# Half-wise wait of the y product on the rounded weight, and two reordered small operations, in an adaptive two-layer LoRA/mixture kernel

**Profile.** One profiled execution on the slowest core, in us unless ns is written; L12 is line 12 of the kernel. 1 busy time (PEld: TensorE's weight loads), 2 busy tenths in 40 slices (PEclk: granted clock), 3 DMA queues, 4 the chain that ended last, 5 costly groups with the idle time before them and its releaser, 6 DMA issues.

```text
span 93.6 us, 1702 instructions
## 1 busy us (share of the span) xinstructions
PE 89.4 (95%) x570; PEld 79.8 (85%) x570; DVE 64.0 (68%) x176; ACT 41.2 (44%) x83; POOL 6.4 (7%) x14
## 2 busy tenths in 40 slices
PE   5999999999999999999999999999999999999970
PEld 5998999955765976998899899989989988999960
DVE  0014039696999799998798987799678764368460
ACT  0063234489299784503841780772277014131200
POOL 7400000000003920000000000000000000000000
PEclk9999999999999999999999999999999999999999
DMA  2999999999994699889965920200020020020006
GB/s 27 374 346 312 394 374 418 406 416 422 404 420 179 147 263 375 285 320 280 313 260 127 360 95 0 112 0 0 0 112 7 0 112 0 0 112 4 0 16 208
DMA packets 5854, 18.72 MB, mean 200 GB/s; under 512 B 660, under 2 KB 1940, under 8 KB 4822
## 3 DMA queue, kind: packets, MB, share of 16 engines
q1 hardware_dynamic: 4260, 16.46, 49.0%
q10 hardware_dynamic: 1586, 2.16, 6.4%
HBM read 16.26 MB, written 2.10 MB: 196 GB/s over the span
## 4 chain that ended last, share of the span: by engine, by line
PE 66%; SPq 11%; DMA 9%; DVE 7%; issue 3%; ACT 1%
DMA cond1f<-cond_dram 9%; PE bank L902 8%; PE bank L904 8%; PE bank L903 8%; PE bank L846 5%; PE bank L839 5%; PE bank L896 3%; PE bank L909 3%; SPq L215 3%; DVE cond1l L594 3%; PE bank L849 2%; PE bank L842 2%; SPq L216 2%; PE bank L873 2%; PE bank L872 2%
## 5 line engine op out<-in xcount | busy, mean ns | idle before, releaser
L594 DVE TENSOR_TENSOR cond1l<-cond1f,cond1h 128x1024 fp32r<-128x1024 f32 x12 | 14.5, 1222 | 3.1 <-ACT cond1h L349 3.1
L902 PE MATMUL bank<-mix1h,yTh 128*128 128x256 f32 (+1 forms) x52 | 16.2, 312 | 0.0
L904 PE MATMUL bank<-mix1h,yTl 128*128 128x256 f32 (+1 forms) x52 | 16.1, 309 | 0.0
L903 PE MATMUL bank<-mix1l,yTh 128*128 128x256 f32 (+1 forms) x52 | 16.0, 308 | 0.0
L349 ACT CAST cond1h<-cond1f 128x1024 fp32r<-128x1024 f32 x12 | 12.6, 1050 | 0.4 <-DMA cond1f<-cond_dram 0.4
L400 ACT ACTIVATE ex<-lg,top 128x8 f32<-128x8 f32 x8 | 2.4, 301 | 19.0 <-DVE top L530 19.0
L903 PEld LDWEIGHTS bank<-mix1l,yTh 128*128 128x128 f32 x52 | 9.8, 189 | 0.0
L902 PEld LDWEIGHTS bank<-mix1h,yTh 128*128 128x128 f32 x52 | 9.8, 189 | 0.0
L904 PEld LDWEIGHTS bank<-mix1h,yTl 128*128 128x128 f32 x52 | 9.8, 188 | 0.0
L752 PE MATMUL bank<-left,xT 128*128 128x84 f32 x64 | 8.0, 276 | 0.1
L752 PEld LDWEIGHTS bank<-left,xT 128*128 128x128 f32 x64 | 7.5, 191 | 0.4 <-DMA xT<-xT_dram 0.2
(11 more groups left out here) (109 smaller groups left out, 185.2 us busy)
## 6 DMA issues: line engine op xcount, KB each, us to landing
cond1f<-cond_dram SPq DMA_DIRECT2D x8, 1024.0 KB, 7.7
xT<-xT_dram SPq DMA_DIRECT2D x4, 512.0 KB, 5.7
xn<-xn_dram SPq DMA_DIRECT2D x4, 512.0 KB, 7.7
out_dram<-out_sb ACTq DMA_DIRECT2D x7, 256.0 KB, 2.1
mix1f<-mix_dram SPq DMA_DIRECT2D x1, 784.0 KB, 9.7
head<-head_dram SPq DMA_DIRECT2D x1, 512.0 KB, 4.0
mix1f<-mix_dram SPq DMA_DIRECT2D x1, 512.0 KB, 10.5
head<-head_dram SPq DMA_DIRECT2D x1, 392.0 KB, 3.2
```

The lines of the kernel that those rows point to most:

```text
L594: TT(cond1l[p][:, ks], cond1f[b % 3][:, ks], cond1h[p][:, ks].bitcast(fp32), ALU.subtract).then_inc(cond1_lo, 1)
L902: mm(ps, yTh[b % 2][:, k], h[:, k], start=k == 0, stop=False, skip_group_check=True)
L903: mm(ps, yTh[b % 2][:, k], l[:, k], start=False, stop=False, skip_group_check=True)
L904: return mm(ps, yTl[b % 2][:, k], h[:, k], start=False, stop=k == K - 1, skip_group_check=True)
```

**Starting point.**

| what | value |
|---|---|
| time, median of 3 runs | 95.56 us (95.06 to 97.4) |
| the profiled execution's own time | 95.39 us |
| its span in the trace | 93.6 us |
| TensorE (PE) busy | 89.4 us, 95% |
| VectorE (DVE) busy | 64.0 us, 68% |
| ScalarE (ACT) busy | 41.2 us, 44% |
| granted TensorE clock | 0.999 |

**Computes.**

```python
# layer 0
c0 = x @ W.T + b + 2 * (x @ A[slot]) @ Bm[slot]      # slot per batch
x  = x + top2_of_4(c0 @ Wr.T) mixture of rank-16 maps of c0
# layer 1
y  = x @ weight[slot1].T                             # slot per batch: the "y product"
x  = x + y @ W_base.T + b_base + top2_of_8(y @ W_gate.T) mixture of rank-16 maps of y
```

**Patch.** Three edits. On ScalarE, `h0T_copy(1)` is put ahead of both halves of batch 1's `cond_hi`; it was between them. On VectorE, `x_lo(1)` is put between the two halves of `cond_lo(1)`; it was behind both. On TensorE, the y product of every split batch waits for the first half of the rounded weight before its first matmul, and for the second half before the third; it waited for both before the first.

```diff
@@ ScalarE
             x_hi(1)
+            h0T_copy(1)
             cond_hi(1, 0)
-            h0T_copy(1)
             cond_hi(1, 1)
@@ VectorE
             cond_lo(1, 0)
+            x_lo(1)
             cond_lo(1, 1)
-            x_lo(1)
             route0(1)
@@ TensorE, y_product(b, half), half == 0
                     pe.wait_ge(x1_hi, n + 1)
-                    pe.wait_ge(cond1_hi, 2 * n + 2)
+                    pe.wait_ge(cond1_hi, 2 * n + 1)
                     for k in range(K):
+                        if k == K // 2:
+                            pe.wait_ge(cond1_hi, 2 * n + 2)
                         mm(y_ps[b][:], x1h[p][:, k], cond1h[p][:, k], start=k == 0, stop=False)
```

**Forecast.** The prediction took a chain through VectorE, from batch 1's weight landing to hw, to bound the kernel where the change acts. Nothing gained plus 0.2 us for the copy: 95.56 + 0.2, about 95.75 us; predicted 95.7, range 95.1 to 96.3.

**After the run.** Run time went up by 0.79%.

| | before | after |
|---|---|---|
| time, median of 16 runs each | 95.43 us | 96.19 us |
| ratio of the times (95% interval) | | 1.0079 (1.0055 to 1.0104) |
| the profiled execution's own time | 95.39 us | 95.88 us |
| its span | 93.6 us | 94.1 us |
| TensorE busy | 89.4 us | 89.3 us |

A forecast was written before the change was run, and what follows sets the result against it.

The forecast's parts named there:

- the sign: Whole kernel: nothing gained on the path and 0.2 us added, so slightly slower.
- the total: Whole kernel: 95.56 + 0.2, about 95.75 us, predicted as 95.7 us, range 95.1 to 96.3.
- What the changed waits free on TensorE: Ahead of batch 1's y product: 0.1 to 0.2 us of TensorE freed, no gain, as TensorE waits for hw until 28.47.
- Swapping x_lo with the second remainder: On VectorE: its sum (2.36 + 0.60 us) stays as it was, so routing starts no earlier.
- A shift of the transposes of hw: On TensorE from 28.47 us: no further wait behind them, so a shift should reach the end nearly whole.
- The copy costs 0.2 us: On ScalarE: rounding waits for the h0T copy until about 21.47 instead of 21.26; remainders, routing, hw, transposes about 0.2 us later.
- bound by VectorE, not by the y product: From batch 1's weight landing (21.23 us): rounding, VectorE's remainders, routing and hw until 28.42 set TensorE's transposes at 28.47.
- The way to a faster time: If TensorE's work set the 28.47 start and the weight landed some tenths later: copy free, 0.2 us gained, 95.35 us.
- lost in the measurement's spread: Whole kernel: change within the measurement's spread; within 2% 0.97, faster by over 2% 0.01, slower by over 2% 0.02.

**Why the prediction was right in the sign and the total, and wrong in the size of the loss.**

The main cause: the h0T copy, put ahead of the rounding of batch 1's weight, holds ScalarE until TensorE has transposed h0 (the low-rank activations of batches 2 to 7). The rounding, VectorE's remainders, the routing of these batches and at last TensorE's transposes of hw, which that routing writes, can then start no earlier than the transpose of h0 allows, even where the weight has landed 1.4 us before. The kernel with this one move alone took 96.31 us against 95.53 (ratio 1.0087, 1.0052 to 1.0122), and with the other two edits and the copy back in its old place it took 95.63 us (ratio 1.0005). The whole change took 96.19 us against 95.43.

Point by point:

- What the changed waits free on TensorE, 0.1 to 0.2 us by the forecast, does not count. Right, though the size was low. With the half-wise wait and the swapped x_lo alone, batch 1's last y product started 0.25 us earlier, and the transposes of hw at 28.48 us, as before (28.47). In later batches there was nothing to free: behind these transposes the trace of before shows no wait on TensorE.
- Swapping x_lo with the second remainder leaves the routing where it is. Right: the same kernel, which contains the swap, shows no change of time. In both orders 2.88 us lie between VectorE's first remainder and the routing's first row (22.34 to 25.22 us before, 22.82 to 25.70 after).
- A shift of the transposes of hw reaches the end nearly whole. Right: they came 0.48 us later in the first pair of traces (28.95 against 28.47) and the span grew by 0.5 us.
- The copy costs 0.2 us, because the transpose it waits for ends when the weight lands (21.27 against 21.26 us). This is the step that failed: the term was mis-sized, by taking the meeting of two events in one execution for a rule. They come from different sources, a DMA and TensorE's stream, and need not meet. In both traces of the changed kernel the weight had landed 1.4 and 1.7 us before the transpose ended, and the rounding started at 21.74 and 21.91 us, each time 0.2 us behind that end; this 0.2 us behind the transpose was forecast rightly. In a second execution of the kernel before, with the weight landed as early (20.1 us), the rounding started at 20.50 us, 1.04 us ahead of the transpose's end. Between these two like executions the transposes of hw come 0.97 us later (28.95 - 27.98) and the span is 1.0 us longer: that is the loss where the weight lands early. Where it landed late, with the copy's place alone changed, the rounding began about 0.35 us behind the landing instead of 0.02, so the loss there is about 0.3 us by estimate. The median loss, 0.76 us, lies between the two. A bare wait for the transpose, with the copy left in its place, cost 0.5 us (ratio 1.0053, 1.0023 to 1.0082), where the prediction had the transpose end 0.01 us behind the landing; a copy of the same size without the wait cost nothing measurable (ratio 0.9994, 0.9966 to 1.0021).
- Where the change acts the kernel is bound by VectorE, not by the y product. True of the trace that the prediction read, but not of every execution: where the weight lands early, TensorE does not wait ahead of the transposes of hw at all, as in the second execution of before. Busy time in the stretch from 26 to 31 us shows it; the rows are, in this order, before, after, and before in that second execution (stretch and its length, then the busy us of TensorE matmul, weight load, VectorE, ScalarE and GpSimd, the granted clock, the DMA share and GB/s):

```profile
26.00:31.00 5.00, 4.87 (x23) 3.01 (x22) 4.37 (x13) 4.88 (x9) 1.32 (x1) 1.00 0.64 259
```
```profile
26.00:31.00 5.00, 4.47 (x18) 2.32 (x16) 4.56 (x16) 4.50 (x9) 0.84 (x1) 1.00 0.65 250
```
```profile
26.00:31.00 5.00, 5.00 (x26) 3.39 (x25) 4.14 (x12) 4.88 (x9) 1.84 (x2) 1.00 0.72 283
```

  TensorE stands 0.13, 0.53 and 0.00 us in these 5 us: in the second execution of before there was nothing to wait for. In both traces of the changed kernel 7.68 us lie between the start of the transpose of h0 and the transposes of hw (28.95 - 21.27 and 29.12 - 21.44), while TensorE's own work between them took 6.71 us in that execution of before (27.98 - 21.27). With these durations TensorE has to wait in every execution of the changed kernel, about 1 us by estimate.
- The way to a faster time, TensorE's own work setting the start of the transposes of hw and the copy being free. Half of it occurs: TensorE did set that start in the second execution of before. But it goes with an early weight, and then the copy is dearest, since the rounding waits for the transpose and not for the weight. The prediction had paired it with a late weight, and a late weight did not make the copy free either: with the copy's place alone changed the weight landed at 21.4 us, but the transpose ended at 21.60.
- The total, 95.7 us in a range of 95.1 to 96.3, held 96.19, because the range was wide: 0.6 us to either side, for a sum whose one term was 0.2. That term, measured at 0.76 us, did not hold, and the change is not lost in the measurement's spread, as was forecast: the interval of the ratio, 1.0055 to 1.0104, does not reach 1.

What stays open: how often the weight lands early over many executions was not counted; of eight traces it did so in four. Why it lands at two different times was not tested. The share of the copy itself in the loss, about 0.3 us by the difference of two ratios (1.0087 and 1.0053) and 0.16 us in the traces, is not clear of the noise in the times.

**What to carry to other kernels.**

Moving a small operation ahead in an in-order engine's list can cost far more than its length, as all behind it then waits for the latest of its waits: 0.27 us of copy brought 0.98 us of standing still. Before pricing such a move, ask what releases the operation and what releases those behind it; if the two come from different sources, here a transfer and a matmul stream, that they meet in one trace says nothing, so read both times from several executions, or reckon with their spread. And a wait freed on the busiest engine is worth nothing while a later wait on the same engine is set by another chain.

**What the runs showed of the hardware.**

The same transfer, in the same order of loads, landed at different times in different executions of one kernel: batch 1's weight landed 8.2 us after its issue in one trace of the kernel before and 7.1 us after it in another, with the issue at 13.03 and 13.01 us. Over all eight traces it took 6.9 to 7.1 us in four and 8.2 to 8.5 us in the other four. The rounding queued behind the h0T copy on ScalarE began 0.1 us before the copy's recorded end (21.74 against 21.58 + 0.27), so of its 0.27 us the h0T copy held up the next operation by 0.16.
